# A Mamba-2 and FFN layer: decays with 128-row operands and FP32R masks, D times x by ScalarE, B and C by kinds of product, filler products, a new call order

**Profile.** The page is one execution under the profiler, slowest core; times in us unless marked ns, Lnnn a source line. Parts: engine busy times, 40 slices in busy tenths (PEclk is TensorE's granted clock), DMA queues, the critical chain, the costliest instruction groups (busy, mean ns, idle before and its releaser), DMA issues.

```text
span 82.6 us, 1487 instructions; the slowest of 8 cores (80.3 to 82.6 us)
## 1 busy us (share of the span) xinstructions
PE 76.1 (92%) x548; PEld 65.1 (79%) x548; DVE 64.4 (78%) x127; ACT 43.6 (53%) x79; POOL 34.5 (42%) x56
## 2 busy tenths in 40 slices
PE   0899999999999989999999999999999969999950
PEld 0886999988777855957697886999899939999940
DVE  0276689899999996997949997979789888997030
ACT  6000291529996499559910701645595789945000
POOL 5435029954204940067009104279106705925400
PEclk9999999999999999999999999999999999999999
DMA  0989999970000000000000000000000000000303
GB/s 0 222 154 270 312 315 325 317 256 15 0 0 0 0 0 0 4 0 0 0 8 0 0 0 0 4 12 0 0 0 0 0 0 8 0 0 0 127 0 127
DMA packets 2905, 5.11 MB, mean 62 GB/s; under 512 B 337, under 2 KB 2130, under 8 KB 2642
## 3 DMA queue, kind: packets, MB, share of 16 engines
q1 hardware_dynamic: 2898, 5.02, 20.8%
HBM read 4.50 MB, written 0.52 MB: 61 GB/s over the span
## 4 chain that ended last, share of the span: by engine, by line
PE 78%; issue 7%; POOL 7%; ACT 3%; DVEq 1%; DVE 1%; POOLq 0%
PE ps_d L819 9%; PE ps_d L656 8%; PE ps_z L806 7%; PE ps_m L774 5%; POOL cs_heads L357 5%; PE ps_z L792 5%; PE ps_m L889 4%; PE ps_d L825 4%; PE ps_z L875 4%; PE ps_m L671 3%; PE ps_m L777 3%; PE ps_m L875 2%; PE ps_t L744 2%; PE ps_z L889 2%; PE ps_t L875 2%
## 5 line engine op out<-in xcount | busy, mean ns | idle before, releaser
L656 PE MATMUL ps_d<-ident 128*128 128x128 f32 x30 | 7.0, 414 | 2.4 <-POOL ident L438 2.4
L376 POOL TENSOR_TENSOR rstd_y<-rstd_y,minus_half 128x1 f32<-128x1 f32 x4 | 3.2, 806 | 14.0 <-DVE rstd_y L1092 14.0
L656 PEld LDWEIGHTS ps_d<-ident 128*128 128x128 f32 x30 | 6.4, 318 | 3.1 <-POOL ident L438 2.4
L1067 DVE SCALAR_TENSOR_TENSOR xbc<-ps_m,params,xbc 128x510 f32<-128x510 f32 (+2 forms) x12 | 8.3, 741 | 0.4 <-ACT xbc L482 0.4
L527 ACT ACTIVATE decay<-ps_m 128x512 f32<-128x512 f32 x10 | 5.4, 595 | 4.9 <-PE ps_m L774 4.0
L819 PE MATMUL ps_d<-wout,yg 128*128 128x256 f32 x32 | 7.8, 386 | 0.0
L819 PEld LDWEIGHTS ps_d<-wout,yg 128*128 128x128 f32 x32 | 5.8, 190 | 1.0 <-issue 0.2
L371 POOL TENSOR_TENSOR xdt<-x_tok,dt 128x512 f32<-128x512 f32 x3 | 3.1, 1041 | 7.5 <-ACT x_tok L520 7.5
L806 PE MATMUL ps_z<-gmat,xdt 128*64 128x128 f32 x96 | 6.2, 278 | 0.0
L671 PE MATMUL ps_m<-xn_h,wx_p 128*128 128x256 f32 (+1 forms) x24 | 5.7, 322 | 0.0
L357 POOL TENSOR_TENSOR cs_heads<-params,cs_l 128x1024 fp32r<-128x1024 f32 x2 | 3.8, 1902 | 4.7 <-DVE cs_s L1058 4.7
(11 more groups left out here) (183 smaller groups left out, 235.0 us busy)
## 6 DMA issues: line engine op xcount, KB each, us to landing
up_raw<-up_q SPq DMA_DIRECT2D x1, 1024.0 KB, 10.8
dn_raw<-down_q SPq DMA_DIRECT2D x1, 1024.0 KB, 13.0
xin<-x SPq DMA_DIRECT2D x2, 256.0 KB, 3.9
wx<-w_x SPq DMA_DIRECT2D x1, 512.0 KB, 7.2
wz<-w_z SPq DMA_DIRECT2D x1, 512.0 KB, 8.2
wout<-w_out SPq DMA_DIRECT2D x1, 512.0 KB, 13.7
out<-outb SPq DMA_DIRECT2D x4, 128.0 KB, 1.7
wx<-w_x SPq DMA_DIRECT2D x1, 264.0 KB, 5.7
```

Source lines behind the costliest of these rows:

```text
L656: pe.matmul(bank[:, 0:P], ident[:, :], ident[:, :], start=True, stop=True)
L1067: dve.scalar_tensor_tensor(a[:, :, back:], p[:, :, 0:SEQ - back], cw[:, j, TAPS - 1 - back:TAPS - back], a[:, :, back:], ALU.mult, ALU.add ...
```

**Starting point.**

- Time, median of 3 runs: 84.66 us (84.51 to 84.77)
- Profiled execution: span of the slowest core: 82.6 us
- PE busy: 76.1 us (92%)
- DVE busy: 64.4 us (78%)
- ACT busy: 43.6 us (53%)
- POOL busy: 34.5 us (42%)
- Chain that ended last, share of PE: 78%
- Chain that ended last, share of POOL: 7%
- `skip` products (L792), 32 records: 4.2 us, mean 278 ns
- decay products with 64 rows (L774), 12 records: mean about 480 ns
- mask products in BF16 (L777), 8 records: 3.1 us, mean 389 ns
- POOL `cs_heads` (L357), 2: 3.8 us, mean 1902 ns
- Granted TensorE clock, median of each die: 1.000 and 1.000

**Task.**

```python
x = x + mamba2(layernorm(x), ...)            # L = 256, d_model 256, d_inner 512, 8 heads of 64
x = x + ffn(layernorm(x), ...)               # 256 -> 1024 -> 256, both weights rounded to MXFP4

zxbcdt = einsum('bld,ed->ble', u, W_in)      # z | x,B,C | dt
xBC = silu(causal_conv4(xBC) + conv_b)
dt = softplus(dt_raw + dt_bias);  A = -exp(A_log);  dA = dt * A
# chunked scan; its result equals, over a whole sequence,
#   y[l] = sum over s <= l of (C[l].B[s]) * exp(cs[l] - cs[s]) * dt[s] * x[s]  +  D * x[l]
yg = y * silu(z)
out = (yg * rsqrt(mean(yg*yg) + eps) * rms_w) @ W_out.T

# MXFP4: blocks of 32 along K, power-of-two scale, codes on the grid 0 .5 1 1.5 2 3 4 6
q, scales = quantize_to_mxfp4(w);  y = x @ (q * scales)
```

**Patch.**

- `chunk_decay` multiplies all 128 rows: `cs_s` has a copy for each sequence, with zeros in the other sequence's 64 rows. The mask product takes an FP32R identity and mask instead of BF16 ones.
- D times x is written into the PSUM bank by ACT (`seed`, four ACTIVATEs for a tile) instead of by PE (`skip`), and `chunk_y` adds to it.
- The projections of B and C are made by kinds of product (high times high, low activations, low weights), each kind waiting only for its own operands.
- dt_bias, A_log and the bias come by a DMA that broadcasts them over the partitions, instead of by a product with a row of ones.
- The rounding of B's, C's and dt's weights goes from DVE to ACT; the low parts of these weights and x's go from DVE to POOL.
- FP4: the two integer steps on DVE (add half a step, cut) become one add and subtract of a large constant; the clamp goes from DVE to POOL.
- `cs_heads` is made in four halves, and the first waits for one of the operands of the decays instead of all three.
- Products that nothing reads (`stay_warm`, `fill_in`) are put in more places of PE's list, and the call order of all four engines is another.

The diff, cut to its core:

```diff
-            sp.dma_start(row_in[:, :], rows.unsqueeze(0)).then_inc(ld_rows, 16)
             sp.dma_start(wx[:, :, 0:E_BC], w_x_v[:, :, 0:E_BC]).then_inc(ld_wbc, 16)
             sp.dma_start(wx[:, :, E_BC:], w_x_v[:, :, E_BC:]).then_inc(ld_wx, 16)
             sp.dma_start(params[:, :], columns).then_inc(ld_params, 16)
+            sp.dma_start(spread[:, :], rows.unsqueeze(0).broadcast_to([P, N_ROWS])).then_inc(ld_rows, 16)
...
-            def spread_cs(i):
-                pool.wait_ge(cs_in, 3)
-                pool.tensor_tensor(heads(cs_heads[:, i, :]), per_head(row_head, P),
-                                   cs_l[:, tok(i)].unsqueeze(1).broadcast_to([P, HEADS, P]),
+            def spread_cs(i, half):
+                pool.wait_ge(cs_in, 1)
+                n = HEADS // 2
+                at = cs_heads[:, i, half * n * P:(half + 1) * n * P].rearrange("p (h q) -> p h q", h=n)
+                pool.tensor_tensor(at, row_head[:, half * n:(half + 1) * n].unsqueeze(2).broadcast_to([P, n, P]),
+                                   cs_l[:, tok(i)].unsqueeze(1).broadcast_to([P, n, P]),
                                    ALU.mult).then_inc(cs_spread, 1)
...
-            def diagonal():
-                pool.wait_ge(ld_params, 16)
-                pool.wait_ge(const_step, 9)
-                pool.tensor_tensor(diag_d[:, :, :], ident[:, :].unsqueeze(1).broadcast_to([P, KI, P]),
-                                   d_skip.unsqueeze(2).broadcast_to([P, KI, P]), ALU.mult).then_inc(diag_ok, 1)
...
+            def low_bc():
+                pool.wait_ge(wbchi, 1)
+                low(pool, wx_p[:, 1, :, 0:E_BC], wx[:, :, 0:E_BC], wx_p[:, 0, :, 0:E_BC]).then_inc(wbclo, 1)
+            def low_x(k):
+                pool.wait_ge(wxhi, k + 1)
+                low(pool, wx_p[:, 1, k, E_BC:], wx[:, k, E_BC:], wx_p[:, 0, k, E_BC:]).then_inc(wxlo, 1)
+            def clamp(w):
+                pool.wait_ge(q_step[w], Q_UNIT)
+                pool.tensor_scalar(q_c[w][:, :], q_c[w][:, :], FP4_TOP, -FP4_TOP, ALU.min, ALU.max).then_inc(q_step[w], 1)
...
             rstd_norm(0, 1)
+            low_bc()
+            low_x(0)
+            low_x(1)
             split_z(0)
-            split_z(1)
-            diagonal()
             dt_plus_one()
             dt_lost()
             dt_end()
-            spread_cs(0)
-            spread_cs(1)
+            split_z(1)
+            scale_out()
+            spread_cs(0, 0)
+            spread_cs(0, 1)
+            spread_cs(1, 0)
+            spread_cs(1, 1)
+            chunk_in(2)
             chunk_in(1)
-            scale_out()
             rstd_gated(0)
-            chunk_in(2)
+            clamp(0)
...
+            def seed(c):
+                if c == 0:
+                    act.wait_ge(silu, XT)
+                    act.wait_ge(zs, KI)
+                if c >= 2:
+                    act.wait_ge(yg_ok, c - 1)
+                for m in range(KI):
+                    last = act.activation(ps_y[c % 2][:, tok(m)], xbc[:, X_TILE + m, tok(c)], ACT.Copy, scale=d_skip[:, m:m + 1])
+                last.then_inc(seeded, 1)
             def squares(c):
                 act.wait_ge(yg_ok, c + 1)
...
+            def exp_a():
+                act.wait_ge(ld_rows, 16)
+                act.activation(a_exp_b[:, :], a_log, ACT.Exp).then_inc(a_exp, 1)
+                act.wait_ge(a_exp, 1)
+                act.activation(a_neg[:, :], a_exp_b[:, :], ACT.Copy, scale=-1.0).then_inc(a_ready, 1)
+            def round_bc():
+                act.wait_ge(ld_wbc, 16)
+                act.activation(wx_p[:, 0, :, 0:E_BC], wx[:, :, 0:E_BC], ACT.Copy).then_inc(wbchi, 1)
...
             taps(1)
+            dt_magnitude()
             taps(2)
-            dt_magnitude()
             taps(3)
             dt_log()
+            exp_a()
             table("silu_and_others")
+            taps(4)
             silu_x(0)
-            taps(4)
             taps(5)
-            round_cs()
+            silu_z(0)
             silu_x(1)
             silu_x(2)
-            silu_z(0)
+            round_cs()
             silu_z(1)
+            silu_x(3)
+            silu_x(4)
             silu_z(2)
-            silu_x(3)
+            silu_x(5)
             silu_z(3)
-            silu_x(4)
-            silu_x(5)
             table("natural_log_exp_and_others")
             chunk_decay(0)
+            seed(0)
             chunk_decay(1)
             chunk_turned(1)
+            seed(1)
+            chunk_turned(2)
             chunk_decay(2)
+            squares(0)
             q_abs(1)
-            chunk_turned(2)
-            squares(0)
+            seed(2)
             chunk_decay(3)
+            squares(1)
+            seed(3)
             chunk_decay(4)
-            squares(1)
+            chunk_turned(3)
             squares(2)
-            chunk_turned(3)
             chunk_decay(5)
+            keep_weights(0)
             split_x2(0)
-            keep_weights(0)
+            squares(3)
...
+            def fill_in():
+                pe.wait_ge(dts, 2)
+                stay_warm(2, ps_t0)
...
-            def in_bc(s):
-                pe.wait_ge(xnlo, s + 1)
-                pe.wait_ge(wbclo, 1)
+            def in_bc(s, part):
+                if part == 0:
+                    pe.wait_ge(wbchi, 1)
+                    pe.wait_ge(xnhi, s + 1)
+                elif part == 1:
+                    pe.wait_ge(xnlo, s + 1)
+                else:
+                    pe.wait_ge(wbclo, 1)
+                a, b = ((0, 0), (0, 1), (1, 0))[part]
                 for j in (B_TILE, C_TILE):
                     e0 = HEADS + j * P
-                    last = split_products(ps_x[j][:, seq(s)], KD, lambda a, k: wx_p[:, a, k, e0:e0 + P],
-                                          lambda b, k: xn_parts[b][:, k, seq(s)])
-                    if s == SEQS - 1:
+                    for k in range(KD):
+                        last = pe.matmul(ps_x[j][:, seq(s)], wx_p[:, a, k, e0:e0 + P], xn_parts[b][:, k, seq(s)],
+                                         start=(s == 0 and part == 0 and k == 0), stop=(part == 2 and k == KD - 1),
...
                 s, i, j = block_of(b)
-                r = slice(ROWS * s, ROWS * (s + 1))
                 if b < 2:
-                    pe.wait_ge(ident_ready, 2)
+                    pe.wait_ge(ident_ready, 3)
                     for m in ((XT - 2, XT - 1), (2, 3))[b]:
-                        pe.wait_ge(conv[m], convs(m))
+                        pe.wait_ge(conv[m], TAPS - 1)
                 else:
                     pe.wait_ge(ex, 1 if b == 2 else b)
-                pe.wait_ge(cs_in, 3)
-                pe.wait_ge(cs_spread, j + 1)
+                pe.wait_ge(cs_in, 3 + 2 * s)
                 for half, ps in enumerate(ps_seg[b]):
-                    last = pe.matmul(ps[:, :], cs_s[r, tok(i if i == j else SEQ_TILES)],
-                                     cs_heads[r, j, half * 512:half * 512 + 512], start=True, stop=i != j)
+                    pe.wait_ge(cs_spread, 2 * j + half + 1)
+                    last = pe.matmul(ps[:, :], cs_s[:, s, tok(i if i == j else SEQ_TILES)],
+                                     cs_heads[:, j, half * 512:half * 512 + 512], start=True, stop=i != j)
                     if i == j:
-                        last = pe.matmul(ps[:, :].rearrange("p (h q) -> p h q", q=P), ident_b[:, :],
-                                         never_b[:, :].unsqueeze(1).broadcast_to([P, HEADS // 2, P]), start=False, stop=True)
+                        last = pe.matmul(ps[:, :].rearrange("p (h q) -> p h q", q=P), ident_r[:, :],
+                                         never_r[:, :].unsqueeze(1).broadcast_to([P, HEADS // 2, P]), start=False, stop=True)
                 last.then_inc(seg, 1)
...
-            def skip(c):
-                if c == 0:
-                    pe.wait_ge(silu, XT)
-                    pe.wait_ge(diag_ok, 1)
-                if c < 2:
-                    pe.wait_ge(zs, KI)
-                else:
-                    pe.wait_ge(yg_ok, c - 1)
-                for m in range(KI):
-                    pe.matmul(ps_y[c % 2][:, tok(m)], diag_d[:, m, :], xbc[:, X_TILE + m, tok(c)], start=(m == 0), stop=False)
             def chunk_y(c):
...
                 pe.wait_ge(xdt_ok[c], 1)
+                pe.wait_ge(seeded, c + 1)
                 for h in range(HEADS):
                     m, rows = h // 2, slice(HEAD * (h % 2), HEAD * (h % 2 + 1))
                     for b in blocks:
                         i = block_of(b)[1]
                         last = pe.matmul(ps_y[c % 2][rows, m * P:(m + 1) * P],
                                          xdt[:, SEQ_TILES * s + i, h * HEAD:(h + 1) * HEAD],
-                                         gmat[:, b % len(BLOCKS), h * P:(h + 1) * P], start=False, stop=(h >= HEADS - 2 and i == j))
+                                         gmat[:, b % len(BLOCKS), h * P:(h + 1) * P], start=False, stop=(h >= HEADS - 2 and i == j),
```

(208 more changed lines are left out.)

144 lines of the change are left out of this document (43 added, 101 removed).

**Estimate beforehand.** The prediction took the kernel as bound by TensorE almost throughout, 76.1 us busy of 82.6. From 84.66 us it took 4.0 for the chunk stage and 1.2 for what precedes it, about 79.5 us, range 77.4 to 82.4.

**Outcome.** New time over old: 0.952, so faster.

| | before | after |
|---|---|---|
| Time, median of all 4 runs | 84.62 us | 81.38 us |
| Time, the two runs of after that the ratio uses | | 80.64 and 80.52 us |
| Ratio after to before | | 0.952 (95% interval 0.950 to 0.954) |
| Profiled execution: span of the slowest core | 82.6 us | 78.9 us |
| First product of B and C, over the 8 cores | 9.5 to 11.7 us | 8.4 to 9.5 us |

In the changed kernel's other two executions one core was about 2 us behind the rest, and they are left out of the ratio. The four stretches at the end of the table are read from every core's own timeline.

The account below looks back on a forecast made before the run.

Parts of the forecast that it names:

- a masked pair of decays: Chunk stage, TensorE: a diagonal pair of decay halves with masks was to fall from 1.48 to 0.94 us, four times.
- 4 us to remain of the 6.1: Chunk stage: 3.6 us of D products and 2.5 of decays leave TensorE, 6.1 us; 4 were expected to come through.
- 78% busy: VectorE's load, given as why not all of the 6.1 us taken off TensorE would come through.
- VectorE loses two of three FP4 passes, so it can follow: VectorE drops two of three 0.69 us passes per weight, 2.8 us, plus early rounding of projection weights, so keeps up.
- The start and the front part give 1 to 1.5 us: Ahead of the chunk stage: earlier B and C and VectorE freed of rounding move its start forward 1 to 1.5 us.
- GpSimd's longer list: GpSimd's longer list before z was named as limiting the 1 to 1.5 us gained ahead of the chunk stage.
- Nothing in the FFN's own products changes: FFN stage at the end: its own products were said to stay unchanged, and the sum has no term for it.

**Why the prediction was right, and where it was not.**

The forecast was 79.5 us; the kernel took 80.5 to 80.6, a ratio of 0.952, inside the range given. The direction and size came out, but the terms of the sum did not fall where they were put, and that the total came so near is in part luck.

**The main cause.** The change takes about 6 us of products off TensorE in the chunk stage: D times x goes to ScalarE, and the decays run at 0.23 us for 512 columns instead of 0.42 and 0.32. Without these two, and with all else of the change in place, the kernel took 85.44 us, no faster than the kernel before (84.0 to 84.9 beside it), and its cores at full clock (a mean granted clock of 0.99 or more) spanned 82.3 us instead of 78.4. Undone singly they cost 1.8 us (D times x back on TensorE, 82.29 us) and 0.9 us (decays over 64 rows with BF16 masks, 81.41 us). That is less than together, and it fits that VectorE was then close behind. The forecast argued from this relief and had the rates right: a masked pair of decays was forecast at 0.94 us, and it took 0.93 behind another decay, four products 0.23 us apart, and about 1.03 behind other work, whose first product takes 0.34.

**"4 us to remain of the 6.1", in the chunk stage: the relief nearly right, the stage's sum not.** The relief gave 3.6 us of the 4: from the first exponential to the FFN the stage takes 28.3 us, and 31.8 with both parts undone. But it took 29.7 before, so only 1.4 us are left of it. The step that the forecast lacks is what the rest of the change adds to this stretch, 2.1 us (31.8 against 29.7). The traces show two places. ScalarE starts its exponentials while TensorE still has the products of C and B and the second decay ahead, 1.4 us (31.52 to 32.91) that were done by then before. And the first `ffn_up` now waits for the turn and the split of an x tile: it starts 1.6 us behind that turn (58.05 to 59.65), where before it followed the last products of the stage at once. Together they are more than the 2.1, and no run undid either, so this split is read from the traces and not shown. VectorE keeps the relief from paying in full. The forecast took it as 78% busy, which is its share of the whole span; in this stretch it was busy 25.4 of 29.7 us before (86%) and is busy 27.0 of 28.2 us after, and the chain that was 78% TensorE is 39% VectorE.

**"VectorE loses two of three FP4 passes, so it can follow": right, and it mattered more than was said.** With the three passes of each weight back on VectorE the kernel took 86.7 us, longer than before the change. The 2.8 us of passes came through fully (31.4 us against 28.3 in the stage on the core that kept its clock). TensorE then waited 2.1 us for VectorE in one piece, and on some cores its granted clock fell from 1.00 to 0.50 behind that wait. A core that kept its clock spanned 81.2 us in all, and one whose clock fell twice 84.3, so a large part of the loss goes with the clock. That VectorE can follow was an enabling condition that the forecast counted as free.

**"The start and the front part give 1 to 1.5 us": 0.7 measured, from larger terms of opposite sign.** On the slowest core B and C began at 9.4 to 9.5 us instead of 11.7, 2.2 to 2.3 us sooner, and the first exponential at 31.4 instead of 32.1, only 0.7 sooner. The difference was eaten between them: 20.35 us before, 21.5 to 22.3 after. By the chain of waits VectorE works there without a break up to its last convolution at 27.92 us, and one subtraction of 0.23 us took 1.24 in it, beside GpSimd's low parts of z; TensorE waited 1.2 us for it. Behind the convolution ScalarE had four more activations, 2.1 us, before it loaded the exponential's table, where in the kernel before the load began 0.9 us behind the last convolution. No run undid either. VectorE's writes of the decay operands also took 1.05 us each while GpSimd spread the running sums, and 0.33 to 0.42 when the spreads were held back, but they stand behind that chain. Holding the spreads back made the kernel slower, 82.8 us and 1.2 us more in the cores at full clock, as its decays came later. The forecast named GpSimd's longer list, but not that it slows VectorE.

**Not in the forecast: the one-row product.** Before, the biases were spread by a product with one row of ones at 6.1 us. Three of eight cores ran the fillers (products that nothing reads) behind it at half rate, 1.65 us instead of 0.94, and began B and C at 11.2 to 11.7 us; since the time is that of the slowest core, they set it. The change loads these values by a broadcasting DMA, and all cores began at 9.5 or sooner. With the fillers of the changed kernel started at 2.4 us, as before, instead of 1.6 it took 80.94 us, and B and C began at 9.1 to 10.3 us on all cores. With three of those fillers replaced by two one-row products, five cores began at 11.5 to 11.9 us and it took 82.40 us. So this part is worth about 1.5 us. The change may not remove it wholly: in one other execution of the changed kernel one core took 80.4 us at clock 1.00 against 77.5 to 78.5 for the rest, and no trace shows where. The earlier fillers are worth at most 0.4, and the splitting of B and C by kinds about 1 us (81.35 us with whole products).

**"Nothing in the FFN's own products changes": true, and the wrong thing to ask.** The FFN took 16.1 us instead of 17.9. With only its old call order back it took 17.9 again, and 19.5 on cores where the clock fell behind the wait ahead of it (83.39 us in all). What had been lost there was a wait of 1.8 us, between turning the two halves of the down weights, for ScalarE's copy and VectorE's split of x. It stood in the chain of the kernel before, between 66.4 and 68.2 us, and the new call order puts that turn ahead of the FFN; the forecast gave it no term. The miss here (1.7 us) and the overrated chunk stage (4.0 forecast, 1.4 measured) are of opposite sign, which is most of why the total came within 1.1 us: that much of it is luck.

**What to carry to other kernels.**

When two engines are both about 80% to 90% busy in a stage, forecast what each can lose and take the smaller: relief of one pays only as far as the other follows, and here each of the two, put back alone, showed as a different loss. Ask of each moved operation what else touches the engine it goes to, and of each new order which wait of the old chain it removes. In a kernel timed by its slowest core, compare all cores of the kernel before first; two groups of cores 2 us apart are a term of their own.

**What the runs showed of the hardware.**

- One-row products early in the kernel, in place of full ones, held back TensorE's full rate. With them at 6 us, five of eight cores took 1.65 us for the next three fillers and began B and C at 11.5 to 11.9 us; the other three took 0.94 us. With full products there no core did so. The windows of the kernel before print a granted clock of 1.00 even where its products took twice as long, in the first 10 us; the trace has no record of the clock up to there (the first one stands at 11.4 us on the slowest core), so the durations have to be read. The Trainium skill, page "TensorE: Matmul & The Clock Gate", section "What's actually happening", has the array throttled by default and released by activity; these traces agree as far as the first fillers go, 0.47 us each at the start and 0.2 to 0.25 later. That one-row products in place of full ones delay the release is shown by the run above alone.
- A wait in the middle of the work was enough for the granted clock to fall from 1.00 to 0.50 on some cores and not on others. Behind a wait of 2.1 us, with the FP4 passes back on VectorE, it cost one core 0.6 us; behind a wait of 1.2 us, with the old order of the FFN, it cost four cores 1.6 us, more than the wait.
- A 64-row FP32R product of 512 columns took 0.23 us behind one like it and 0.43 behind a 128-row BF16 one, and the BF16 mask behind it 0.32. Behind 128-row products without BF16 it took 0.43 as well.
- Small operations of VectorE became as long as the GpSimd operation beside them: three writes over 64 rows took 1.04 to 1.07 us instead of 0.33 to 0.42, and one subtraction 1.24 us instead of 0.23.
